# Two pairs' attention products in one group of every second pair, part of them on PSUM banks of finished products

**Trace summary.** The page is one execution under the profiler, slowest core; times in us unless marked ns, Lnnn a source line. Parts: engine busy times, 40 slices in busy tenths (PEclk is TensorE's granted clock), DMA queues, the critical chain, the costliest instruction groups (busy, mean ns, idle before and its releaser), DMA issues. The chain is left out here.

```text
span 1447.6 us, 20895 instructions
## 1 busy us (share of the span) xinstructions
PE 1435.2 (99%) x8280; PEld 1148.8 (79%) x8280; DVE 882.2 (61%) x1312; ACT 547.3 (38%) x851; POOL 388.8 (27%) x296
## 2 busy tenths in 40 slices
PE   9999999999999999999999999999999999999997
PEld 7888888888888888888887777777777777777775
DVE  7986354545545454554688566566666656666664
ACT  6645132232413223241353444344344434434432
POOL 0005040220404022040454332332333233233330
PEclk9999999999999999999999999999999999999999
DMA  8100301211030121103333544544453454445333
GB/s 290 66 0 1 118 15 59 74 59 59 15 117 15 59 73 59 59 15 118 130 90 97 178 135 137 175 164 133 150 178 130 138 179 160 135 151 178 119 120 118
DMA packets 133809, 154.47 MB, mean 107 GB/s; under 512 B 83408, under 2 KB 85456, under 8 KB 133712
## 3 DMA queue, kind: packets, MB, share of 16 engines
q1 hardware_dynamic: 133712, 153.13, 31.6%
HBM read 117.44 MB, written 35.65 MB: 106 GB/s over the span
## 5 line engine op out<-in xcount | busy, mean ns | idle before, releaser
L363 PE MATMUL psum<-mc,vop 128*128 128x512 f32 x896 | 352.6, 394 | 1.2 <-DVE u L777 0.7
L363 PE MATMUL psum<-op,mc 128*128 128x512 f32 x896 | 350.4, 391 | 0.6 <-DVE op L774 0.6
L364 PE MATMUL psum<-mc,vop 128*128 128x512 f32 x896 | 348.9, 389 | 0.0
L365 PE MATMUL psum<-op,mc 128*128 128x512 f32 x896 | 348.7, 389 | 0.0
L364 PE MATMUL psum<-op,mc 128*128 128x512 f32 x896 | 348.7, 389 | 0.0
L365 PE MATMUL psum<-mc,vop 128*128 128x512 f32 x896 | 348.6, 389 | 0.0
L1098 POOL TENSOR_TENSOR op_raw<-xr 128x512 f32<-128x512 f32 x64 | 100.0, 1594 | 541.8 <-PE psum L365 541.8
L363 PEld LDWEIGHTS psum<-mc,vop 128*128 128x128 f32 x896 | 168.1, 188 | 62.0 <-issue 26.0
L363 PEld LDWEIGHTS psum<-op,mc 128*128 128x128 f32 x896 | 168.2, 188 | 36.6 <-DVE op L774 1.1
L365 PEld LDWEIGHTS psum<-mc,vop 128*128 128x128 f32 x896 | 168.2, 188 | 35.3
L365 PEld LDWEIGHTS psum<-op,mc 128*128 128x128 f32 x896 | 168.2, 188 | 35.0
(11 more groups left out here) (83 smaller groups left out, 1513.3 us busy)
## 6 DMA issues: line engine op xcount, KB each, us to landing
xr<-x_t SPq DMA_DIRECT2D x128, 256.0 KB, 4.7
rows<-x SPq DMA_DIRECT2D x64, 512.0 KB, 4.5
out<-rows SPq DMA_DIRECT2D x63, 512.0 KB, 2.6
xp<-x_t SPq DMA_DIRECT2D x64, 256.0 KB, 3.4
xp<-x_t SPq DMA_DIRECT2D x128, 128.0 KB, 3.5
wa<-wq_t SPq DMA_DIRECT2D x16, 256.0 KB, 7.1
wb<-wk_t SPq DMA_DIRECT2D x16, 256.0 KB, 7.1
mc_raw<-w_v SPq DMA_DIRECT2D x4, 1024.0 KB, 6.7
```

The source lines that it names most:

```text
L363: nc.tensor.matmul(dst, left[0], right[0], start=first, stop=False, skip_group_check=chain)
L364: nc.tensor.matmul(dst, left[0], right[1], start=False, stop=False, skip_group_check=chain)
L365: return nc.tensor.matmul(dst, left[1], right[0], start=False, stop=last, skip_group_check=chain)
```

**Old kernel.**

| what | value |
|---|---|
| time, median of 3 runs (lowest to highest) | 1449.68 us (1448.72 to 1449.79) |
| the profiled execution: its time, its span | 1449.43 us, 1447.6 us |
| TensorE (PE) busy | 1435.2 us, 99% of the span |
| VectorE (DVE), ScalarE (ACT), GpSimd (POOL) busy | 61%, 38%, 27% |
| granted TensorE clock of the core | 0.999 |
| spacing of the matmuls of a product in a pair | 0.227 us |
| residual add of a block (VectorE L777), its statistics (L1021) | 0.69 us, 0.70 us |
| normalising one tile of rows (ScalarE L702) | 1.25 us |

**Computes.**

```python
def gnn(feature, graph, weight, wq, wk):
    output = einsum('bni,io->bno', feature, weight)
    q = einsum('bni,io->bno', feature, wq)
    k = einsum('bni,io->bno', feature, wk)
    alpha = einsum('bno,bmo->bnm', q, k)
    alpha = maximum(alpha, 0.0) * (graph != 0)
    alpha = softmax(alpha, axis=1)
    return einsum('bnm,bmo->bno', alpha, output)

def reference(x, adj, weight, wq, wk):      # x: 128 x 64 x 1024 float32, weights 1024 x 1024
    return layernorm(x + gnn(x, adj, weight, wq, wk), axis=-1)   # eps 1e-5
```

**Modification.** The attends of pairs j-2 and j-1 are now both made in pair j, for every even j from 2 on, between its products 2 and 3. The odd pairs up to 29 have no attends; pair 31 has those of pair 30 there. The attends of the odd pair of each two are written into banks 1 to 4, whose products are finished and read out by then. The three intermediate sums (`us`) get a third buffer and `v21` a second. VectorE's residual adds for both pairs follow each other in the even pair, the statistics of the first pair too, and those of the second come in the odd pair after it. ScalarE normalises both tiles of the first pair in the following odd pair, ahead of the copy after product 2, and the two of the second pair where it did before. SyncE stores two pairs' rows and loads two pairs' rows in the odd iterations; in the last one it stores pairs 28 and 29 and loads 30 and 31. In iteration 31 VectorE's instructions on the rows of pair 30 stand ahead of its add that releases product 6 (`v_c22`), as those of the pair before did.

```diff
--- before.py
+++ after.py
@@ -85,10 +85,11 @@
         wv_s2 = place("wv_s2", [P, HALF, H], f32, 200 * KIB)
         xp = place("xp", [P, 2, 4, H], f32, 112 * KIB)
         tp = place("tp", [P, 4, H], f32, 128 * KIB)
-        us = [place("u0", [P, 3, H], f32, 192 * KIB), place("u1", [P, 3, H], f32, 186 * KIB)]
+        us = [place("u0", [P, 3, H], f32, 192 * KIB), place("u1", [P, 3, H], f32, 186 * KIB),
+              place("u2", [P, 3, H], f32, 136 * KIB)]
         vop = place("vop", [P, 7, 2, H], f32r, 144 * KIB)
         rows = [place("rows0", [P, 2, D], f32, 176 * KIB), place("rows1", [P, 2, D], f32, 200 * KIB)]
-        v21 = place("v21", [P, H], f32, 184 * KIB)
+        v21s = [place("v21_0", [P, H], f32, 184 * KIB), place("v21_1", [P, H], f32, 142 * KIB)]
 
         at = place("at", [P, 2, 2, NODES], f32, 212 * KIB)
         small = 218 * KIB
@@ -205,6 +206,15 @@
             if i in TP_AT:
                 return tp[:, TP_AT[i], :]
             return xp[:, j % 2, {OP_B11: B11, OP_B21: B21, OP_B22: B22}[i], :]
+
+
+
+        BLOCKS = (C11, C22, C21, C12)
+
+        def attend_bank(j, b):
+            if j % 2 == 1 and j < PAIRS - 1:
+                return {C11: 1, C22: 3, C21: 2, C12: 4}[b]
+            return 4 + b
 
         def row_tile(j, a):
             return 2 * (j // TILES) + a, j % TILES
@@ -331,18 +341,22 @@
                     sp.wait_ge(wv_lo, 7)
                     load_rows(1)
                     load_at(1)
-                else:
-                    store_rows(j - 1, 0)
-                    store_rows(j - 1, 1)
-                    if j + 1 < PAIRS:
+                elif j >= 2 and j % 2 == 0:
+                    sp.wait_ge(attended[C21], j)
+                    sp.wait_ge(attended[C12], j)
+                    if j == 7 * TILES:
+                        sp.wait_ge(attn_stored, 16 * SGS)
+                    load_at(j)
+                    load_at(j + 1)
+                elif j >= 3:
+                    for p in (j - 3, j - 2):
+                        store_rows(p, 0)
+                        store_rows(p, 1)
                         for a in range(2):
-                            sp.wait_ge(rows_stored[(j - 1) % 2][a], 16 * ((j - 1) // 2 + 1))
-                        load_rows(j + 1)
-                        sp.wait_ge(attended[C21], j)
-                        sp.wait_ge(attended[C12], j)
-                        if j + 1 == 7 * TILES:
-                            sp.wait_ge(attn_stored, 16 * SGS)
-                        load_at(j + 1)
+                            sp.wait_ge(rows_stored[p % 2][a], 16 * (p // 2 + 1))
+                        load_rows(p + 2)
+            store_rows(PAIRS - 2, 0)
+            store_rows(PAIRS - 2, 1)
             store_rows(PAIRS - 1, 0)
             g, t = row_tile(PAIRS - 1, 1)
             sp.wait_ge(half_normed, 1)
@@ -443,13 +457,26 @@
 
 
                 a = b // 2
-                u = us[j % 2]
+                u = us[j % 3]
+                bank = attend_bank(j, b)
                 pe.wait_ge(at_loaded[j % 2], 48 * (j // 2 + 1))
                 pe.wait_ge({C11: v_c11, C21: v_c21, C12: v_c12, C22: v_c22}[b], j + 1)
-                wait(pe, added[b], j)
-                v = {C11: u[:, 0, :], C21: v21[:, :], C12: u[:, 1, :], C22: u[:, 2, :]}[b]
+
+                if bank == 1:
+                    pe.wait_ge(v_c21, j + 1)
+                elif bank == 2:
+                    pe.wait_ge(v_c11, j + 2)
+                elif bank == 3:
+                    pe.wait_ge(v_c12, j + 1)
+                elif b == C12 and bank == 4:
+                    pe.wait_ge(added[C11], j)
+                else:
+                    wait(pe, added[b], j)
+                    if bank == 4:
+                        wait(pe, added[C12], j)
+                v = {C11: u[:, 0, :], C21: v21s[j % 2][:, :], C12: u[:, 1, :], C22: u[:, 2, :]}[b]
                 for g in range(2):
-                    last = nc.tensor.matmul(psum[GRAPHS[1 - g if a else g], 4 + b, :], at[GRAPHS[g], j % 2, a, :],
+                    last = nc.tensor.matmul(psum[GRAPHS[1 - g if a else g], bank, :], at[GRAPHS[g], j % 2, a, :],
                                             v[GRAPHS[g], :], start=True, stop=True)
                 last.then_inc(attended[b], 1)
 
@@ -528,27 +555,36 @@
                     pe.wait_ge(c12_ready, 4 * SGS - 3 + j)
                 else:
                     pe.wait_ge(v_c21, j - 1)
+                    if j % 2 == 1:
+                        pe.wait_ge(added[C11], j - 1)
                 pair_product(j, 0, chain, True)
                 if j == 0:
                     pe.wait_ge(c12_ready, 4 * SGS - 1)
                 else:
                     pe.wait_ge(v_c11, j)
+                    if j >= 3 and j % 2 == 1:
+                        pe.wait_ge(added[C21], j - 1)
                 pair_product(j, 1, psum[:, 2, :], True)
                 pe.wait_ge(p1s_copied, j + 1)
                 pair_product(j, 2, chain, False)
                 if j == 0:
                     pe.wait_ge(c12_ready, 4 * SGS)
                     score_block(B12, y2, False, True).then_inc(scored, 1)
-                else:
-                    if j == 1:
+                elif j % 2 == 0:
+                    if j == 2:
                         pe.wait_ge(scores_read, SGS)
-                    attend(j - 1, C11)
-                    attend(j - 1, C22)
-                    attend(j - 1, C21)
-                    attend(j - 1, C12)
+                    for b in BLOCKS:
+                        attend(j - 2, b)
+                    for b in BLOCKS:
+                        attend(j - 1, b)
+                elif j == PAIRS - 1:
+                    for b in BLOCKS:
+                        attend(j - 1, b)
                 pe.wait_ge(u2s_copied, j + 1)
                 pair_product(j, 3, chain, False)
                 wait(pe, v_c12, j)
+                if j >= 2 and j % 2 == 0:
+                    pe.wait_ge(added[C22], j)
                 pair_product(j, 4, psum[:, 3, :], True)
                 pe.wait_ge(u3s_copied, j + 1)
                 pair_product(j, 5, chain, False)
@@ -721,11 +757,13 @@
             for j in range(PAIRS + 1):
                 more = j + 1 < PAIRS
                 here = j < PAIRS
-                u = us[j % 2]
+                u = us[j % 3]
+
+                two = here and j >= 3 and j % 2 == 1
                 if here:
                     pair_hi(j, OP_B22)
                     act.wait_ge(pair_done, 7 * j + 1)
-                    wait(act, attended[C11], j - 1)
+                    wait(act, attended[C11], j - 2)
                     copy(u[:, 0, :], psum[:, j % 2, :]).then_inc(p1s_copied, 1)
                 if more:
                     pair_hi(j + 1, OP_B11)
@@ -735,26 +773,31 @@
                         act.wait_ge(prod_done, ALL)
                         act.wait_ge(wv_s4, 1)
                         split_hi(P3, wv_s2[:, :, :]).then_inc(wv_hi, 1)
+                if two:
+                    normalise(j - 3, 0)
+                    normalise(j - 3, 1)
                 if here:
                     act.wait_ge(pair_done, 7 * j + 3)
-                    wait(act, attended[C12], j - 1)
+                    wait(act, attended[C12], j - 2)
                     copy(u[:, 1, :], psum[:, j % 2, :]).then_inc(u2s_copied, 1)
                 if more:
                     pair_hi(j + 1, OP_T2)
                 if here:
                     act.wait_ge(pair_done, 7 * j + 4)
-                    wait(act, attended[C22], j - 1)
+                    wait(act, attended[C22], j - 2)
                     copy(u[:, 2, :], psum[:, j % 2, :]).then_inc(u3s_copied, 1)
                 if more:
                     pair_hi(j + 1, OP_T3)
                 if j == 0:
                     softmax_exp()
-                if j > 0:
+                if two:
+                    normalise(j - 2, 0)
+                elif j == PAIRS:
                     normalise(j - 1, 0)
                 if more:
                     pair_hi(j + 1, OP_T1)
-                if 0 < j < PAIRS:
-                    normalise(j - 1, 1)
+                if two:
+                    normalise(j - 2, 1)
                 elif j == PAIRS:
                     act.wait_ge(shift_ready, 2 * PAIRS)
                     r = rows[1][:, 1, H:]
@@ -762,10 +805,13 @@
                         .then_inc(normed, 1)
                 if here:
                     act.wait_ge(pair_done, 7 * j + 6)
-                    wait(act, attended[C21], j)
-                    copy(v21[:, :], psum[:, j % 2, :]).then_inc(v_c21, 1)
+                    wait(act, attended[C21], j - 1)
+                    copy(v21s[j % 2][:, :], psum[:, j % 2, :]).then_inc(v_c21, 1)
                 if more:
                     pair_hi(j + 1, OP_T4)
+                if j == PAIRS - 1:
+                    normalise(j - 1, 0)
+                    normalise(j - 1, 1)
 
 
         @block.vector
@@ -1011,14 +1057,23 @@
             pair_lo(0, OP_T1)
             pair_lo(0, OP_T4)
 
```

(72 more changed lines are left out.)

**Outcome.** Slower: a run takes 1.1% more time than it did.

The changed kernel took 1465.4 us (median of 5 runs, 1464.58 to 1465.88) against 1449.0 us for the kernel before (median of 5 runs, 1448.72 to 1449.79): a ratio over the runs of 1.0109, 95% interval 1.0098 to 1.012 (the two medians alone give 1.0113). It is slower by 16.4 us; the profiled spans grew by 16.0 us, from 1447.6 to 1463.6.

The account below looks back on a forecast made before the run. TensorE, busy in 99% of the span, was taken to bound the stage. 1449.7 - 4 (saved edges) + 16 (bare copy wait) + 5 (late rows at the end) = 1466.7 us; predicted 1466.5 us, range 1460 to 1472.

Parts of the forecast that it names:

- the main term: Odd pairs, between products 2 and 3: waiting for ScalarE's copy of the shared bank costs 16 us.
- the bare copy: Odd pairs: product 3 waits for ScalarE's copy, no longer hidden under attends; 14 x 1.1 + 0.9 = 16 us.
- The end: Pair 31: pair 30's rows land near 17 us, VectorE's add releasing product 6 is done near 24, not 18.5; 5 us more.
- The saved edges: Between products and attends: fifteen groups vanish, each saving 0.27 us of fixed cost, 4 us in all.
- The release: Odd pairs, between the end of ScalarE's copy and product 3: about 0.1 us.
- The sum: Whole kernel: 1449.7 - 4 + 16 + 5 = 1466.7 us.
- What it excluded: New bank waits outside the copy wait and the end: VectorE has over a microsecond in hand on each.
- The strongest rival: Odd pairs: product 3 not held by the copy, end rows in time, only edges saved: 1445.5 us; faster given 0.03.

**Why the prediction was right.**

Predicted were 1466.5 us, in a range of 1460 to 1472; measured were 1465.4 us (1449.0 before). The cause was the one named, and the main term and the sum held. Two terms were off and made up for each other in part: the merging saved more than forecast (5.1 us, not 4) and the bare copy cost more (16.7 us, not 16). The end came near its size (4.45 us, not 5) in part by luck: the wait forecast there was too long, and two delays that were not forecast filled it up.

**Main cause.** The change takes the attention products out of every second pair, and with them the only work that stood between product 2 and product 3 of that pair. Both accumulate in the same PSUM bank, and product 3 may not start before ScalarE has copied out what products 0 and 2 left. That copy was hidden under the attends and is bare in 15 pairs now. With products 3 and 5 of these pairs on a bank of their own, so that product 3 waits for no copy, and the merged groups and the end as changed, the kernel took 1448.6 us instead of 1465.4; in the trace each wait was worth 1.11 us, 16.7 us for fifteen at that price. It needs no merging either: the old kernel with nothing changed but its odd pairs' attends moved ahead of product 2 took 1464.0 us, 14.7 us more than unmoved.

**The saved edges (predicted 4 us).** The prediction held that going from the products to the 64x64 attends and back has a fixed cost, and that 15 such places fall away. True; mis-sized. It took a slot of attends (four 64x64 matmuls, one in each quadrant; two blocks fill two slots) for 0.45 us, read from the starts of the first and the last, which left 0.27 us for a place. With every group of the old kernel split in two (1462.5 us instead of 1449.3), two slots filled 1.34 us from the matmul ahead to the one behind, where four had filled 2.20 us, so a slot is 0.43 us and more of the gap is fixed: the 31 extra places cost 0.42 us each. With both costs of the change taken out (the copy wait and the late last rows), the merging alone gained 5.4 us (1444.09 us beside 1449.51 us), 0.36 us a place; set against the trace of the kernel before, that of the kernel without the copy wait gives 0.34 us, 5.1 us for fifteen. The Trainium skill, TensorEngine Tiling (Array Packing), section Key Properties, says that changing the tiling mode drains the engine. By that rule going to 64x64 tiles and back has a cost whatever stands in the group, and these runs agree with it: a place costs 0.34 to 0.42 us. They do not separate the drain from the first weight load behind it.

**The bare copy (predicted 16 us: 1.1 us in 14 pairs and 0.9 us in pair 1, which is 16.3).** Right, and for the reason given: in pair 29 product 3 started 1.19 us after product 2's last matmul where 0.23 is ordinary, with a slow next matmul behind. About 0.14 us of this comes from the two normalisations ahead of the copy: the copy started 0.57 us after that matmul's start, where it had been 0.43 us. The prediction had 0.2 us for them, which its own figures do not give: two of 1.25 us behind ScalarE's operand copy that ends at 1019.54, or until "about 1021.9", would start the copy 0.3 to 0.5 us later than the 1021.57 of the kernel before. In the trace the two took 2.36 us together. The release, for which the prediction put 0.1 us without a row, shows 0.05 us between the copy's end (1392.45) and product 3. The gap without them measured 0.98 us a pair in the old kernel with its attends moved.

**The end (predicted 5 us).** The size came out near (4.45 us in the traces; with early rows for the last two pairs 1460.31 us, 5.1 us less than 1465.4), and the cause was the one named: pair 28 must be normalised, stored and its buffer filled with pair 30's rows within pair 31. The size of the step behind it was off. The prediction had the rows at 17 us into the pair and the add for product 6 done at 24; in the trace, pair 31 starting at about 1426.4, VectorE began on the rows 13.5 us in and the add was done 20.4 us in. Pair 28 was normalised 5.8 us in instead of 9, as ScalarE has no operands of a next pair to split in the last pair (in pair 29, where it has, the two normalisations end 8.6 us in); the 7.7 us from there to the rows, and the 6.9 us from the rows to the add, were near the prediction's 8 and 7. TensorE's wait was 1.87 us, not 5. Two things that the prediction did not have brought the sum back up. First, the granted clock fell behind that wait:

```profile
1446.00:1448.00 2.00, 1.14 (x9) 1.00 0.39 86
1448.00:1450.00 2.00, 2.00 (x8) 0.58 0.89 268
1450.00:1452.00 2.00, 2.00 (x7) 0.56 0.97 295
1452.00:1454.00 2.00, 1.60 (x7) 1.00 0.92 375
```

These are stretches of the changed kernel's trace (its length, TensorE busy and its matmuls, granted clock, DMA share, GB/s). Eight spacings of product 6's matmuls were 0.42 us in the mean instead of 0.23 (1448.32 to 1451.69), 1.55 us lost. Second, the very last attend waited for VectorE's add of block C12 (1453.99 to 1454.66), which stands behind the late rows of pair 31 (waits of 3.46 and 0.76 us for them): from the attend of block C21 to it were 2.25 us (1452.52 to 1454.77), where it was 0.90 us in the kernel before:

```profile
1433.06 0.39 PE L365 MATMUL psum<-mc,vop 128*128 128x512 f32 x1
1433.38 1.09 PE L452 MATMUL psum<-u,at 64*64 64x512 f32 x8
...
1437.36 1.08 PE L452 MATMUL psum<-v,at 64*64 64x512 f32 x4
1438.26 1.08 PE L452 MATMUL psum<-u,at 64*64 64x512 f32 x4
```

Set side by side from product 5's last matmul on, the two traces add up: 1.93 us more to the attends behind it (2.25 and 0.32 us), 1.68 us more for these attends and product 6, 1.35 us more to the last attend, and 0.51 us less for the work after it (8.83 and 9.34 us), 4.45 us in all.

**The sum.** The prediction had -4 + 16 + 5 = +17 us. The traces have -5.1 + 16.7 + 4.45 = 16.0 us, which is what the spans grew by (the first two are fifteen times the price of a place in the middle of the stage); the medians differ by 16.4 us. Its main term carried it. **What it excluded** held too: the prediction left VectorE more than a microsecond in hand on each wait for a new bank, and up to pair 30 TensorE's only waits of the stage in the trace are the fifteen for the copy. At the very end a wait for a bank would hold TensorE if the first did not: with VectorE's add for product 6 put ahead of pair 30's rows, the kernel still took 1465.93 us, with a wait of 3.17 us for the last residual add of pair 30 in its place.

**The strongest rival,** that product 3 is not held by the copy, would have given 1445.5 us (1449.7 - 4 is 1445.7). The kernel without either cost ran at 1444.09 us, so that figure was near for what the merging alone is worth, and the condition was the false part.

**What to carry to other kernels.**

Before a group of work is moved on the engine that bounds the kernel, look at what it hides where it stands: here 2 us of small matmuls covered a PSUM copy of 0.6 us and its hand-over, and merging them gained 0.35 us a place and laid bare 1.1 us. If two groups are to be merged, something else must fill the old place, or the next product needs another bank. And where work is put off by a pair, follow it to the last iteration: a buffer that is filled every second round may be wanted in the same round at the end.

**What the runs showed of the hardware.**

- In the changed kernel a gap of 1.19 us from start to start (0.81 us idle in the profile) in every second pair left the granted clock at 1.00 over the whole stretch of 809 to 1411.5 us, while behind one idle time of 1.87 us (2.25 us from start to start) it fell to its half level, some 1.5 us after the matmuls had begun again. In the same place, one idle time of 1.10 us left it at 1.00 for the 4 us of matmuls behind it (the kernel without the copy wait), and one of 3.17 us was followed by 0.63 and 0.51 in the stretches 1448 to 1450 and 1450 to 1452 us (the kernel with VectorE's add for product 6 first). With the last rows early, and no wait there, it stayed at 1.00. The spacing shows both levels: 0.227 us at 2.4 GHz and 0.43 us at 1.2 GHz, the latter with a granted clock of 0.51 from 1448.3 to 1451.7 us. The Trainium skill, TensorE: Matmul & The Clock Gate, section What's actually happening, names these two levels; the trace agrees, and a mean of 0.58 over 2 us is taken here as a mixture of the two.
- A pass of four 64x64 float32 matmuls in the four quadrants takes 0.43 us, and a visit to them from the full array has a fixed cost of 0.34 to 0.42 us.
- The first 128x512 matmul behind a wait or behind the attends is followed by the next after 0.33 to 0.34 us and not 0.23. A wait is therefore about 0.1 us dearer than the gap before it, and the profile's idle time (0.81 us) is well below what the wait cost (1.11 us).
